# Second attention: a second part of the softmax normalisation made by ScalarE

## The chip, the cores and the metric

The kernel runs on one core of one Trainium2 chip. The core has TensorE (PE in the profile, its weight loads PEld), VectorE (DVE), ScalarE (ACT), GpSimd (POOL) and SyncE (SP), which here only issues transfers. Each engine has a program of its own and takes its instructions in order; they meet by semaphores. The metric is device time in microseconds of one execution.

## The reference, cut to what matters

A chain of six blocks works on x of 4 x 512 tokens by 256: feed-forward with experts, a first attention, the experts again, a gated feed-forward with 2:4 sparsity, the second attention, and that feed-forward again. The change is in the second attention (16 heads of 128, causal, 512 tokens, 4 batches, so 64 heads in all):

```python
q = (x @ wq.T + bq).reshape(b, s, N_HEADS, D_K)      # k and v likewise
q = rope(q); k = rope(k)                             # x * cos + rotated(x) * sin
attn = jnp.einsum('bihd,bjhd->bhij', q, k) / np.sqrt(D_K)
attn = jnp.where(causal[None, None], -jnp.inf, attn)
attn = jax.nn.softmax(attn, axis=-1)
o = jnp.einsum('bhij,bjhd->bihd', attn, v)
return o @ wo.T + bo + residual
```

## The kernel before

All matrix products of the stage work on pairs of a high and a low part: a float32 number is rounded to a short format by ScalarE (`_hi`), and VectorE subtracts that from the number (`_lo`); TensorE then makes three products of the parts (helper lines 61 to 63).

One step of the loop is one head n. The rows of a head's 512 x 512 scores stand in four tiles of 128 queries; being causal, tile i has (i + 1) x 128 columns. They are worked on in three parts (`PARTS`): part 0 is tile 3 (512 columns), part 1 is tiles 2 and 0 (384 and 128 columns), part 2 is tile 1 (256 columns). For each part TensorE makes the scores (`pe_scores`), VectorE the negative maximum of each row (`dve_max`, line 1031), ScalarE the exponential with its sum (`act_exp`, line 1040), and VectorE the inverse of the sum (`dve_norm`, line 1053). The rows are then multiplied by their inverse: part 0 by ScalarE (`act_norm_first`, line 1048), parts 1 and 2 by VectorE (line 1059). In the next step TensorE turns the rows in three groups (`pe_turn`, line 1077, 3 + 4 + 3 transposes), ScalarE and VectorE make the two parts of what was turned (`act_pT`, `dve_pT`), and TensorE multiplies it with the values (`pe_values`, line 1101).

The order of the work is written by hand, a step being software-pipelined over four heads. In step n TensorE does: turns 0 and 1 of head n, the scores of part 0 of head n + 1, turn 2, the scores of part 1, the values of head n, the first half of the projection of head n + 3, the scores of part 2, its other half, the projection out of head n, and the values' projection of a later head. ScalarE does: the three `act_pT`, the exponential of part 0 of head n + 1, the head's output (`act_oT`), the exponential of part 1, the multiply of part 0, the exponential of part 2, the high parts of K and Q of head n + 2 (`take_qk`, line 1930), two copies of the projections of head n + 3 to the tile `raw` (`take_raw`, line 1925, each of which waits until VectorE has read what it overwrites), and the values' high part (`take_values`, line 1934).

`raw` is one buffer. From it SyncE swaps the halves of the partitions by a transfer to `swapped`, GpSimd multiplies that by the sine (line 1999), VectorE multiplies `raw` in place by the cosine (`turn_by`, line 2033), and GpSimd adds the two (line 2003). The projections stand in the two banks in which turns 0 and 1 are made a step later, so each turn waits for its `raw`:

```python
if left > 2:
    pe.wait_ge(s_raw, n * 2 + 5)
core.pe_turn(pe, n, 0)
if left > 2:
    pe.wait_ge(s_raw, n * 2 + 6)
core.pe_turn(pe, n, 1)
```

In even heads the head's output is kept in two parts: VectorE makes the low one (`dve_oT`, line 1146) behind the maximum of part 2, and the projection out waits for it. In odd heads it is not split. In the first batch twelve steps also split the weights of a later pair of heads: ScalarE the high part (line 1917), VectorE the low part (`split`, line 2026) between the two products with the cosine. At the end of a batch (every 16 heads) the next batch's input is turned, and VectorE adds the result to x.

The first attention uses the same class `Core` with `first_by_act` off, so that VectorE makes all its multiplies.

Of the kernel before, what the change touches and what calls it, by code (L numbers as in the profile page):

```python
# [17 lines left out]
ACT = mybir.ActivationFunctionType  # L18
# [962 lines left out]
class Core:  # L981
# [59 lines left out]
                                  accum_out=self.sum[:, i:i + 1])  # L1041
        last.then_inc(self.exp, 1)

    def act_norm_first(self, act, n):

        act.wait_ge(self.inverted, n * 3 + 1)
        (i,) = self.PARTS[0]
        act.activation(self.row(i), self.row(i), ACT.Copy, scale=self.inv[:, i:i + 1]).then_inc(self.normed_act, 1)

    def dve_norm(self, dve, n, part):  # L1050
        dve.wait_ge(self.exp, n * 3 + part + 1)
        for i in self.PARTS[part]:
            last = dve.reciprocal(self.inv[:, i:i + 1], self.sum[:, i:i + 1])
        last.then_inc(self.inverted, 1)
        if part == 0 and self.first_by_act:
            return
        dve.wait_ge(self.inverted, n * 3 + part + 1)
        for i in self.PARTS[part]:
            last = dve.tensor_scalar(self.row(i), self.row(i), self.inv[:, i:i + 1], None, ALU.mult)
        last.then_inc(self.normed, 1)  # L1060
# [5 lines left out]
    def pe_turn(self, pe, n, part):  # L1066
        if self.first_by_act:
            if part == 0:
                pe.wait_ge(self.normed_act, n + 1)
            if part < 2:  # L1070
                pe.wait_ge(self.normed, n * 2 + 1 + part)
        elif part < 2:
            pe.wait_ge(self.normed, n * 3 + 2 + part)
        for j in self.TURNS[part][0]:
            col = TURN_AT[TB - j]
            for i in range(j, TB):
                last = pe.transpose(self.turn_bank[part][:, col + (i - j) * P:col + (i - j + 1) * P],  # L1077
                                    self.row(i)[:, j * P:(j + 1) * P], self.c.ident[:])
        last.then_inc(self.turned, 1)
# [674 lines left out]
def mha(nc, c, name, a, weights, following, ln, after):  # L1754
# [3 lines left out]
    scale = DK ** -0.5  # L1758
    with ExitStack() as outer:
# [28 lines left out]
        core = Core(nc, ctx, name + "_core", c, DK, values, kT, qT, [c.bank[2], c.bank[3], c.bank[4]], first_by_act=True)  # L1788
# [13 lines left out]
        with nc.Block() as block:  # L1802
# [111 lines left out]
            @block.scalar  # L1914
            def _(act):
                def split(p, i):
                    act.activation(piece_of(w_hi, p, i), piece_of(nat, p, i), ACT.Copy).then_inc(s_w_hi, 1)

                def take_raw(n, head, earlier=True):

                    for i in range(2):
                        act.wait_ge(s_proj, n * 2 + i + 1)
                        if earlier:
                            act.wait_ge(s_qk_lo, n * 2 + i - 1)
                        act.activation(raw[:, i, :], qk_bank[i][:], ACT.Identity, bias=bias_of[i][:, head:head + 1], scale=1.0).then_inc(s_raw, 1)

                def take_qk(n):
                    for i, (dst, by) in enumerate(((kT, scale), (qT, 1.0))):
                        act.wait_ge(s_rot, n * 2 + i + 1)
                        act.activation(dst[0][:], raw[:, i, :], ACT.Copy, scale=by).then_inc(s_qk_hi, 1)  # L1930

                def take_values(job, of, i):
                    act.wait_ge(s_v, job + 1)
                    act.activation(v[of][0][:, 2 * i:2 * i + 2, :], v_bank[:].rearrange("p (t d) -> p t d", t=2), ACT.Copy).then_inc(s_v_hi, 1)

                def normal(b, rows):
                    ln.act_normal(act, b, lambda t: xn[:, t, :], rows)

                weights.wait(act, "0")
                for i in range(2):  # L1940
                    split(0, i)
                if not ln.ahead:
                    normal(0, lambda t: c.x[:, t, :])
                act.wait_ge(s_columns, 16)
                x.act(act, 0)
                take_raw(0, 0, False)
                for i in range(2):
                    take_values(i, 0, i)
                weights.wait(act, "1")
                for i in range(2):  # L1950
                    split(1, i)
                take_qk(0)
                take_raw(1, 1)
                for part in range(3):
                    core.act_exp(act, 0, part)
                core.act_norm_first(act, 0)
                for p in range(2, PAIRS):
                    weights.wait(act, str(p))
                take_qk(1)
                take_raw(2, 2)  # L1960

                def step(n, b, head, pair, u, tail, first, last):
                    left = H - tail if last and tail is not None else H
                    core.act_pT(act, n, 0)
                    core.act_pT(act, n, 1)
                    core.act_pT(act, n, 2)
                    if first and tail is None:
                        split(pair(4), u % 2)
                    if left > 1:
                        core.act_exp(act, n + 1, 0)  # L1970
                    core.act_oT(act, n, bv[:, head(0):head(0) + 1], split=u % 2 == 0)
                    if tail == H - 3 and not last:
                        x.act(act, b + 1)
                    if left > 1:
                        core.act_exp(act, n + 1, 1)
                        core.act_norm_first(act, n + 1)
                        core.act_exp(act, n + 1, 2)
                    if left > 2:
                        take_qk(n + 2)
                    if left > 3:  # L1980
                        take_raw(n + 3, head(3))
                    if tail == H - 4:
                        take_values(n + 2, 1, 0)
                        take_values(n + 3, 1, 1)
                    elif tail != H - 3 and left > 2:
                        take_values(n + 2, (u // 2 + 1) % 2, u % 2)
                    if tail == H - 4 and not last:
                        normal(b + 1, lambda t: at(c.x, (b + 1) * TB + t))
                    if tail == H - 2 and last and after:
                        after.act_first(act, x.turned)  # L1990

                mha_heads(act, step)

            @block.gpsimd
# [28 lines left out]
            def _(dve):  # L2023
# [61 lines left out]
                def step(n, b, head, pair, u, tail, first, last):  # L2085
# [17 lines left out]
                        x.dve(dve, b + 1)  # L2103
                    if left > 1:
                        core.dve_max(dve, n + 1, 2)
                    if u % 2 == 0:
                        core.dve_oT(dve, n, bv[:, head(0):head(0) + 1])
                    if left > 2:
                        low_qk(n + 2)
                    if left > 1:  # L2110
                        core.dve_norm(dve, n + 1, 1)
                        core.dve_norm(dve, n + 1, 2)
                    if tail == H - 1:
                        dve.wait_ge(core.y_done, b + 1)
# [143 lines left out]
```

## Time and profile before

| | us |
|---|---|
| median of 3 runs | 2317.65 (2315.13 to 2327.41) |
| the profiled execution, its own time | 2323.22 |
| its span in the trace | 2321.5 |
| busy in the span: PE, PEld | 2119.4, 1884.0 |
| busy in the span: DVE, ACT, POOL | 1634.4, 1310.9, 748.0 |

The loop of the second attention runs from 1361.8 us of the span (the first transposes of head 0) to about 2130 us. In the timelines a row has its start, its duration, engine, line, operation, output and inputs, shape and count; in brackets the idle time of the engine ahead of it and what ended that. In the list of waits a row has who waited for whom, the sum, the number of times and the longest.

### The profile page before, as it was taken

What the parts mean: (1) busy time and instruction counts of PE and PEld (TensorE: products, weight loads), DVE (VectorE), ACT (ScalarE), POOL (GpSimd) and SP (SyncE); (2) the same over time, 40 slices, a digit from 0 to 9 for tenths busy, and PEclk for the clock granted to TensorE, in tenths of its full rate; (3) what the DMA queues carried; (4) which work ended last, traced back from release to release, by engine and by line L of the source; (5) the groups of instructions that cost most, each with busy time, mean ns of one, the idle gap of its engine ahead of it and who ended that gap; (6) DMA issues with size and microseconds to landing.
All of it is one profiled execution on the core that took longest, in us unless ns stands there. A gap on an engine that the chain in (4) does not pass through costs nothing. (4 is left out here: it accounts for less than half of the span.)

```text
span 2321.5 us, 38124 instructions
## 1 busy us (share of the span) xinstructions
PE 2119.4 (91%) x13024; PEld 1884.0 (81%) x13024; DVE 1634.4 (70%) x3505; ACT 1310.9 (56%) x2941; POOL 748.0 (32%) x715
## 2 busy tenths in 40 slices
PE   7999979999999988999889679989998999996896
PEld 6888869889898977888778568878987988885686
DVE  6555558888887887545488578867776777775785
ACT  5333367767676765333344357666766766775442
POOL 3100042222222313000045345444444444442444
PEclk9999989999999998999999879999999999998898
DMA  4000030000000002000200211111211221222001
GB/s 187 1 1 0 14 124 12 1 12 0 11 0 0 1 0 102 1 0 1 91 1 0 73 33 40 46 37 46 46 46 39 46 55 38 46 46 73 1 1 36
DMA packets 36872, 76.03 MB, mean 33 GB/s; under 512 B 10467, under 2 KB 14565, under 8 KB 34021
## 3 DMA queue, kind: packets, MB, share of 16 engines
q1 hardware_dynamic: 36740, 74.33, 11.1%
q8 instruction: 76, 1.25, 0.2%
q14 instruction: 56, 0.45, 0.1%
HBM read 34.99 MB, written 2.10 MB: 16 GB/s over the span
## 5 line engine op out<-in xcount | busy, mean ns | idle before, releaser
L1999 POOL TENSOR_TENSOR mha_swapped<-mha_swapped,mha_sin 128x512 f32<-128x512 f32 x128 | 166.4, 1308 | 340.4 <-DMA mha_swapped<-mha_raw 339.7
L471 ACT ACTIVATE moe_silu<-bank 128x512 f32<-128x512 f32 x112 | 66.9, 597 | 318.0 <-PE bank L63 318.0
L2003 POOL TENSOR_TENSOR mha_raw<-mha_raw,mha_swapped 128x512 f32<-128x512 f32 x128 | 191.0, 1509 | 91.7 <-DVE mha_raw L2033 91.7
L564 DVE TENSOR_TENSOR moe_h<-moe_silu,bank 128x512 f32<-128x512 f32 x112 | 77.1, 688 | 201.6 <-ACT moe_silu L471 194.2
L200 POOL TENSOR_TENSOR ln_rstd<-ln_var_eps,minus_half 128x4 f32<-128x4 f32 x24 | 28.0, 1167 | 520.2 <-DVE ln_var_eps L195 520.2
L61 PE MATMUL bank<-moe_xT_hi,moe_w_hi 128*128 128x512 f32 x448 | 179.8, 401 | 2.8 <-DVE moe_xT_lo L254 2.8
L63 PE MATMUL bank<-moe_xT_hi,moe_lo 128*128 128x512 f32 x448 | 180.2, 402 | 0.0
L62 PE MATMUL bank<-moe_xT_lo,moe_w_hi 128*128 128x512 f32 x448 | 180.1, 402 | 0.0
L1518 POOL TENSOR_TENSOR mla_q_sin<-mla_q,mla_sin 128x128 f32<-128x128 f32 x128 | 56.3, 460 | 355.0 <-ACT mla_q L1426 355.0
L1040 ACT ACTIVATE mla_core_p<-bank,mla_core_neg_max 128x512 f32<-128x512 f32 (+3 forms) x256 | 134.3, 527 | 54.3 <-DVE mla_core_neg_max L1031 54.2
L1040 ACT ACTIVATE mha_core_p<-bank,mha_core_neg_max 128x512 f32<-128x512 f32 (+3 forms) x256 | 133.4, 526 | 54.4 <-DVE mha_core_neg_max L1031 52.1
L1031 DVE TENSOR_REDUCE mha_core_neg_max<-bank 128x1 f32<-128x512 f32 (+3 forms) x256 | 118.3, 483 | 59.6 <-PE bank L1025 59.3
L1091 DVE TENSOR_TENSOR mla_core_pT_lo<-bank,mla_core_pT_hi 128x384 fp32r<-128x384 f32 (+1 forms) x192 | 114.5, 599 | 56.8 <-ACT mla_core_pT_hi L1085 56.3
L1085 ACT ACTIVATE mla_core_pT_hi<-bank 128x384 fp32r<-128x384 f32 (+1 forms) x192 | 100.9, 526 | 94.7 <-PE bank L1077 94.7
L851 POOL TENSOR_TENSOR ffn_h_lo<-ffn_h,ffn_h_hi 128x512 fp32r<-128x512 f32 x64 | 102.5, 1633 | 131.4 <-ACT ffn_h_hi L798 131.4
L61 PE MATMUL bank<-moe_w_hi,moe_h_hi 128*128 128x256 f32 x448 | 128.1, 286 | 9.9 <-DVE moe_h_lo L574 9.9
L1031 DVE TENSOR_REDUCE mla_core_neg_max<-bank 128x1 f32<-128x512 f32 (+3 forms) x256 | 118.3, 483 | 17.4 <-PE bank L1025 10.5
L62 PE MATMUL bank<-moe_lo,moe_h_hi 128*128 128x256 f32 x448 | 126.7, 283 | 0.0
L63 PE MATMUL bank<-moe_w_hi,moe_h_lo 128*128 128x256 f32 x448 | 126.4, 282 | 0.0
L1085 ACT ACTIVATE mha_core_pT_hi<-bank 128x384 fp32r<-128x384 f32 (+1 forms) x192 | 94.9, 527 | 52.1 <-PE bank L1077 51.2
L1091 DVE TENSOR_TENSOR mha_core_pT_lo<-bank,mha_core_pT_hi 128x384 fp32r<-128x384 f32 (+1 forms) x192 | 109.4, 593 | 16.7 <-ACT mha_core_pT_hi L1085 16.0
L61 PE MATMUL bank<-mha_xT_hi,mha_w_hi 128*128 128x512 f32 x256 | 108.5, 424 | 13.0 <-DVE mha_lo L2026 7.7
(268 smaller groups left out, 7672.9 us busy)
## 6 DMA issues: line engine op xcount, KB each, us to landing
mha_swapped<-mha_raw SPq DMA_DIRECT2D x256, 128.0 KB, 2.3
mha_nat_nat<-in_L_attn_pairs SPq DMA_DIRECT2D x8, 1024.0 KB, 9.5
moe_nat<-in_L_ffn_tiles SPq DMA_DIRECT2D x4, 1536.0 KB, 12.7
moe_nat<-in_L_ffn_tiles SPq DMA_DIRECT2D x4, 1152.0 KB, 9.4
mla_batch<-mla_down SPq DMA_DIRECT2D x4, 640.0 KB, 3.2
x<-in_L_attn_hidden_states SPq DMA_DIRECT2D x4, 512.0 KB, 7.5
mla_nat_o<-in_L_attn_o SPq DMA_DIRECT2D x1, 2048.0 KB, 9.5
ffn_nat_g<-in_L_ffn_w_gate SPq DMA_DIRECT2D x4, 512.0 KB, 9.5
```

Of the source, the lines that this page charges most:

```text
L61: pe.matmul(out, w[0], x[0], start=start, stop=False, skip_group_check=True)
L62: pe.matmul(out, w[0], x[1], start=False, stop=False, skip_group_check=True)
L63: return pe.matmul(out, w[1], x[0], start=False, stop=stop, skip_group_check=True)
L471: act.activation(silu[n % 2][:], g_bank[n % 2][:], ACT.Silu).then_inc(s_silu, 1)
L564: dve.tensor_tensor(h[n % 2][:], silu[n % 2][:], u_bank[n % 2][:], ALU.mult).then_inc(s_h, 1)
L851: pool.tensor_tensor(hs[q][1][:, j, :], h[q][:, j, :], hs[q][0][:, j, :].bitcast(F32), ALU.subtract).then_inc(s_lo, 1)
L1031: last = dve.tensor_reduce(self.neg_max[:, i:i + 1], self.score(i), AX_X, ALU.max, negate=True)
L1040: last = act.activation(self.row(i), self.score(i), ACT.Exp, bias=self.neg_max[:, i:i + 1], scale=1.0, accum_out=self.sum[:, i:i + 1])
L1085: act.activation(self.pT[0][:, col:col + width], self.turn_bank[part][:, 0:width], ACT.Copy).then_inc(self.pT_act, 1)
L1091: dve.tensor_tensor(self.pT[1][:, col:col + width], self.turn_bank[part][:, 0:width], self.pT[0][:, col:col + width].bitcast(F32), ALU.sub ...
L1999: pool.tensor_tensor(swapped[:, i, :], swapped[:, i, :], sin[:], ALU.mult).then_inc(s_sin, 1)
L2003: pool.tensor_tensor(raw[:, i, :], raw[:, i, :], swapped[:, i, :], ALU.add).then_inc(s_rot, 1)
```

## The change

ScalarE also multiplies the rows of part 1 (384 and 128 columns) by their inverse, behind the exponential of part 2. VectorE makes for parts 0 and 1 the inverses only; those of part 1 stand now right behind the maximum of part 2, ahead of the head output's low part and of the low parts of K and Q. The multiply of part 2 stays with VectorE and in its place. TensorE's first turn waits for both of ScalarE's multiplies, its second turn for VectorE's.

```diff
-    def act_norm_first(self, act, n):
+    def act_norm(self, act, n, part):
-        act.wait_ge(self.inverted, n * 3 + 1)
-        (i,) = self.PARTS[0]
-        act.activation(self.row(i), self.row(i), ACT.Copy, scale=self.inv[:, i:i + 1]).then_inc(self.normed_act, 1)
+        act.wait_ge(self.inverted, n * 3 + part + 1)
+        for i in self.PARTS[part]:
+            last = act.activation(self.row(i), self.row(i), ACT.Copy, scale=self.inv[:, i:i + 1])
+        last.then_inc(self.normed_act, 1)
...
-        if part == 0 and self.first_by_act:
+        if part < 2 and self.first_by_act:
             return
...
             if part == 0:
-                pe.wait_ge(self.normed_act, n + 1)
-            if part < 2:
-                pe.wait_ge(self.normed, n * 2 + 1 + part)
+                pe.wait_ge(self.normed_act, n * 2 + 2)
+            if part == 1:
+                pe.wait_ge(self.normed, n + 1)
...
                 for part in range(3):
                     core.act_exp(act, 0, part)
-                core.act_norm_first(act, 0)
+                for part in range(2):
+                    core.act_norm(act, 0, part)
...
                         core.act_exp(act, n + 1, 1)
-                        core.act_norm_first(act, n + 1)
+                        core.act_norm(act, n + 1, 0)
                         core.act_exp(act, n + 1, 2)
+                        core.act_norm(act, n + 1, 1)
...
                         core.dve_max(dve, n + 1, 2)
+                        core.dve_norm(dve, n + 1, 1)
                     if u % 2 == 0:
                         core.dve_oT(dve, n, bv[:, head(0):head(0) + 1])
                     if left > 2:
                         low_qk(n + 2)
                     if left > 1:
-                        core.dve_norm(dve, n + 1, 1)
                         core.dve_norm(dve, n + 1, 2)
```

## Rows read from the trace of the kernel before

**Rows 1.** The profile's page, its first line: the span.

```profile
span 2321.5 us, 38124 instructions
```

**Rows 2.** Busy time by stretch: start:end, length, then PE, PEld, DVE, ACT, POOL.

```profile
1393.00:1441.00 48.00, 44.01 (x275) 38.76 (x274) 40.62 (x82) 33.45 (x74) 23.40 (x16) 1.00 0.17 38
1595.00:1685.00 90.00, 90.00 (x580) 81.60 (x579) 65.27 (x157) 64.34 (x147) 43.84 (x32) 1.00 0.22 51
```

**Rows 3.** Groups by shape, 1350 to 2130 us: count, busy us, mean ns, idle ahead.

```profile
L1048 ACT ACTIVATE mha_core_p<-mha_core_p,mha_core_inv 128x512 f32<-128x512 f32 x64 | 46.6, 729 | 1.4 <-DVE mha_core_inv L1053 1.4
...
L1040 ACT ACTIVATE mha_core_p<-bank,mha_core_neg_max 128x384 f32<-128x384 f32 x64 | 36.7, 573 | 0.0
...
L1059 DVE TENSOR_SCALAR mha_core_p<-mha_core_p,mha_core_inv 128x384 f32<-128x384 f32 x64 | 26.9, 421 | 2.3
...
L1040 ACT ACTIVATE mha_core_p<-bank,mha_core_neg_max 128x128 f32<-128x128 f32 x64 | 23.6, 369 | 0.0
...
L1059 DVE TENSOR_SCALAR mha_core_p<-mha_core_p,mha_core_inv 128x128 f32<-128x128 f32 x64 | 18.0, 281 | 0.0
```

**Rows 4.** The list of waits, 1350 to 2130 us.

```profile
PEld bank L61 <- DVE mha_core_oT_lo L1146: 10.9, 32, 1.9
...
PE bank L1077 <- DVE mha_core_p L1059: 7.5, 6, 2.7
...
ACT mha_qT_hi L1930 <- POOL mha_raw L2003: 5.2, 10, 0.6
```

**Rows 5.** Timeline of TensorE's weight loads, an even head and the next.

```profile
1661.51 0.79 PEld L1077 LDWEIGHTS bank<-ident,mha_core_p 128*128 128x128 f32 x7
...
1669.60 0.19 PEld L61 LDWEIGHTS bank<-mha_w_hi,mha_core_oT_hi 128*128 128x128 f32 x1 [0.17 <-DVE mha_core_oT_lo L1146]
...
1672.45 0.79 PEld L1077 LDWEIGHTS bank<-ident,mha_core_p 128*128 128x128 f32 x7
...
1683.68 0.35 PEld L1077 LDWEIGHTS bank<-ident,mha_core_p 128*128 128x128 f32 x3
```

**Rows 6.** Timeline of ScalarE, the same even head.

```profile
1669.39 0.62 ACT L1930 ACTIVATE mha_kT_hi<-mha_raw 128x512 fp32r<-128x512 f32 x1
1669.91 0.62 ACT L1930 ACTIVATE mha_qT_hi<-mha_raw 128x512 fp32r<-128x512 f32 x1
1670.77 1.35 ACT L1925 ACTIVATE mha_raw<-bank,mha_columns 128x512 f32<-128x512 f32 x2 [0.24 <-DVE mha_kT_lo L2037]
```

**Rows 7.** Timeline of VectorE, the same even head (first row: head before).

```profile
1660.27 0.62 DVE L1059 TENSOR_SCALAR mha_core_p<-mha_core_p,mha_core_inv 128x384 f32<-128x384 f32 x2
...
1665.84 0.68 DVE L2033 TENSOR_TENSOR mha_raw<-mha_raw,mha_cos 128x512 f32<-128x512 f32 x1
1666.44 0.15 DVE L1053 RECIPROCAL mha_core_inv<-mha_core_sum 128x1 f32<-128x1 f32 x1
1666.51 0.67 DVE L2033 TENSOR_TENSOR mha_raw<-mha_raw,mha_cos 128x512 f32<-128x512 f32 x1
1668.46 0.42 DVE L1031 TENSOR_REDUCE mha_core_neg_max<-bank 128x1 f32<-128x256 f32 x1 [1.28 <-PE bank L1025]
```

**Rows 8.** Timeline of GpSimd, the same even head.

```profile
1663.14 2.56 POOL L1999 TENSOR_TENSOR mha_swapped<-mha_swapped,mha_sin 128x512 f32<-128x512 f32 x2 [4.75 <-DMA mha_swapped<-mha_raw]
```

**Rows 9.** Timeline of a head whose swap landed late, 1630 to 1634 us.

```profile
1630.83 2.53 POOL L1999 TENSOR_TENSOR mha_swapped<-mha_swapped,mha_sin 128x512 f32<-128x512 f32 x2 [5.60 <-DMA mha_swapped<-mha_raw]
...
1632.42 1.49 DVE L2033 TENSOR_TENSOR mha_raw<-mha_raw,mha_cos 128x512 f32<-128x512 f32 x1
```

**Rows 10.** Timeline of two heads of the first batch, 1422 to 1435 us.

```profile
1422.74 1.71 DVE L2033 TENSOR_TENSOR mha_raw<-mha_raw,mha_cos 128x512 f32<-128x512 f32 x1
...
1425.50 0.19 PEld L61 LDWEIGHTS bank<-mha_w_hi,mha_core_oT_hi 128*128 128x128 f32 x1 [0.84 <-DVE mha_core_oT_lo L1146]
...
1434.51 0.19 PEld L61 LDWEIGHTS bank<-mha_xT_hi,mha_w_hi 128*128 128x128 f32 x1 [1.38 <-DVE mha_lo L2026]
```

## The prediction

> **What bounds the kernel now.** I read the span first [rows 1], then the engines' shares by stretch inside the second attention [rows 2]. Only that stage is touched: some 770 us, 64 heads. In its later batches TensorE is busy all of the time and VectorE, ScalarE and GpSimd are not (90.00 of 90 us against 65, 64 and 44), so a step there is as long as TensorE's work. In the first batch, where VectorE also splits weights, TensorE idles 4 of 48 us and VectorE is the fullest after it. The list of waits then says what TensorE waits for in the stage [rows 4]: the low part of the head output (32 times, 10.9 us at the weight loads), the normalised rows (7.5 us in 6 times, heads where something came late). Last come the timelines of one even head of the steady part, engine by engine [rows 5 to 8], to see how much each chain has to spare at the point where TensorE needs it. The reader is to see there that the chains end within tenths of a microsecond of TensorE's arrival.
>
> **The price of the moved operation.** ScalarE's multiply over 512 columns takes 0.729 us; its exponentials over 384 and 128 take 0.573 and 0.369, that is 0.80 ns a column [rows 3]. So the multiplies over 384 and 128 columns are 0.627 and 0.423 us. Neighbours on ScalarE overlap by 0.10 (an instruction of 0.62 at 1669.39, the next at 1669.91) [rows 6], which leaves 0.53 + 0.32 = 0.85 us on ScalarE's queue. Bounds: 0.74 if they cost what the exponentials cost, 1.05 if nothing overlaps. I take 0.85, being the nearest row (the same operation). VectorE loses 0.421 + 0.281 [rows 3], about 0.53 with its overlap.
>
> **What VectorE's relief gives.** The two multiplies stood behind the low parts of K and Q, which wait for ScalarE's high parts. Those now come 0.85 later, so the last multiply (256 columns) is ready at about the same time as before: 0.85 later, 0.53 for the multiplies and 0.2 to 0.25 for the two inverses and their wait earlier. Behind it VectorE idled until the values arrive. So the gain of the removal is nothing in a steady head, because ScalarE's delay eats it. The Trainium skill ("SBUF — State Buffer", Who interferes with whom) says that a VectorE tensor_scalar between SBUF tensors can take the port pair that GpSimd needs; by that rule removing two of them frees GpSimd. Here they run at 1660.27 [rows 7], in the middle of 4.75 us in which GpSimd waits for a transfer [rows 8], so by the rows it gives nothing; only by the rule would it be up to 0.5 us of GpSimd's time a head.
>
> **What is queued behind the multiply on ScalarE.** The high parts of K and Q, then the two copies of the projections to raw (which wait for the low parts of VectorE), then the values. All move by 0.85. Three things hang on raw:
>
> (a) TensorE's second group of transposes, which overwrites the bank that the second raw is read from. The raws end at 1670.77 + 1.35 = 1672.12; the seven transposes begin at 1672.45, 0.11 apart, the second group at 1672.79 [rows 5, 6]. With 0.85 the raw ends at 1672.97, and with the 0.05 that a signal takes TensorE is held 0.23. An odd head is 0.29 longer for TensorE (11.23 against 10.94 [rows 5]), so it arrives that much later, and 0.85 just fits.
>
> (b) The inverses themselves: two reciprocals now stand ahead of the low part of the head output on VectorE, in even heads. A reciprocal's successor starts 0.07 later [rows 7], so that part ends 0.14 later, and TensorE's weight load already waits 0.17 for it [rows 5]. Lower bound nothing (in most of the 32 heads only the weight load waits, the matmul behind it runs on), upper 0.14; I take 0.14, since load and matmul stand at the edge. (a) and (b) don't add: TensorE, 0.14 late from (b), is held only 0.09 more by (a), and half of that goes into the wait for the low values that follows. So 0.18 per even head, for 24 even heads after the first batch: 4.3 us (bounds 3.4 with 0.14, 5.5 with 0.23).
>
> (c) The half swap (a DMA), GpSimd's product with the sine, and VectorE's product with the cosine, in place on raw. GpSimd's two products run from 1663.14 to 1665.70 [rows 8]; VectorE's first product starts at 1665.84 and takes 0.68 [rows 7]. Where GpSimd's products ran later (1630.83 to 1633.36) VectorE's, started at 1632.42, took 1.49 and ended 0.55 after them [rows 9]: the two exclude each other. With raw 0.85 later GpSimd ends at 1666.55, and VectorE's first product is stretched to end at 1667.10 instead of 1666.52: 0.6 late. The named section of the Trainium skill has it so: a VectorE instruction with two SBUF inputs and a GpSimd instruction that reads SBUF block each other, the first one for its whole length. The trace agrees by the 1.49. In a steady head this is hidden: VectorE idles 1.28 ahead of the third maximum [rows 7], which leaves 0.7. In the first batch it isn't. There the split follows that product, and in odd heads TensorE waits 1.38 for it; in even heads the second product, blocked already (1.71), and the third maximum follow, and the head output's low part, for which TensorE waits 0.84 [rows 10]. Each of these waits grows by 0.6, in even heads by 0.6 + 0.14. Of the twelve heads with a split I count eight; in the first two and in two more, where a late transfer disturbs the order, I take nothing, with a microsecond either way. 8 x 0.6 + 4 x 0.14 = 5.4 us.
>
> **The rest.** At the turn of a batch (three times) TensorE waits for VectorE's multiplies [rows 4]; those waits go over to raw, 0.25 longer: 0.8. Ten times the high Q waits for GpSimd, 5.2 us in all [rows 4]; there the swap was late, and now VectorE's product is caught by GpSimd's more often: I take 0.3 each, 3 us (nothing to 8). Ahead of the loop VectorE's relief lies on the path (0.65 less), at the last head ScalarE's 0.85 does: 0.2. The first attention runs unchanged.
>
> Sum: 4.3 + 5.4 + 0.8 + 3.0 + 0.2 = 13.7 us. The profiled execution's own time is 2323.2, which makes 2336.9; that execution lies 5.6 above the median of the runs, 2317.65, so for a median I forecast 2331, 0.6% slower. About 0.5% (11.6 us) is what a measurement of this kernel can tell from no change, and the forecast lies at that edge.
>
> **The rivals.** Hidden: TensorE's matmuls run on over the delayed weight loads, (a) and (b) vanish, and the first batch's splits find GpSimd's late products out of their way, as VectorE then gets the port first. For it: the wait for the head output shows 32 times at the loads but little at the matmuls; against: the first batch's waits are several times longer than any such cover. Time: 0 to 5 us more, 2318 to 2323.
>
> The chain through ScalarE becomes the bound in every head: third maximum, exponential, multiply, K, low K, raws, transposes. For it: (a) misses by 0.23 in even heads at 0.85, and at 1.05 misses in both kinds (0.43 and 0.14). It decides once the multiplies cost more than 0.91, where odd heads miss too. Time: 30 pairs of heads by 0.43 + 0.14 = 17, with the first batch and the rest 26: 2344.
>
> Faster: TensorE's waits for VectorE's multiplies (7.5) and the high Q's for GpSimd (5.2) [rows 4] go, since Q is asked for 0.85 later and the first rows no longer need VectorE, while raw still comes in time. It decides if the multiplies cost less than 0.6 on ScalarE, below my lower bound, or if raw doesn't hold the transposes. Time: 2317.65 - 12.7 = 2305 at the best, 2312 with half of it.
>
> **The numbers.** Forecast 0.50, hidden 0.24, ScalarE's chain 0.16, faster 0.10. The range goes from 2316 to 2344: below it lies most of the faster case, above it the worse half of ScalarE's. Slower by over 0.5% (above 2329.2): ScalarE's chain and about two thirds of the forecast, 0.49. Within: the rest of the forecast (0.17), hidden (0.24) and half of faster (0.06), 0.47. Faster by over 0.5%: 0.04.
>
> **What would show it.** ScalarE's multiplies over 384 and 128 columns at 0.63 and 0.42 us, 64 each. VectorE's first product with the cosine in the steady heads near 1.25 us instead of 0.68, with the third maximum still waiting for TensorE. In the first batch, longer waits of TensorE for the split and for the head output's low part. A period of a pair of heads in the later batches of 22.3 to 22.4 us instead of 22.17 (10.94 and 11.23). A wait of the transposes for raw in even heads; none for VectorE's multiplies. The forecast is wrong if raw comes in time, if VectorE's stretched product makes the third maximum late in steady heads too (then slower than all this), or if the order in the first batch turns over.

## The result, and the profile after

The changed kernel takes 2333.43 us (median of 10 runs, 2329.41 to 2336.64) against 2317.99 us of the kernel before on the same chip (10 runs): a ratio of 1.0066, 95% interval 1.0055 to 1.0078, that is 15.4 us slower. The changed kernel's own profiled execution took 2333.64 us.

The page's first line, for [rows 1]:

```profile
span 2331.9 us, 38090 instructions
```

Busy time in the two stretches of [rows 2]; the columns are the stretch, its length, PE, PEld, DVE, ACT, POOL:

```profile
1393.00:1441.00 48.00, 42.34 (x264) 37.14 (x263) 38.03 (x71) 35.21 (x81) 23.10 (x16) 1.00 0.16 36
1595.00:1685.00 90.00, 89.21 (x569) 79.98 (x568) 64.59 (x140) 69.17 (x160) 44.24 (x32) 1.00 0.21 48
```

In the first batch TensorE now idles 5.7 of 48 us, where it idled 4.0. In the later batches 0.8 of 90 us are lost, all of it in two waits for ScalarE's copies to raw in heads of 12.00 and 11.44 us, where others take 11.23 and 11.05. That isn't what the change costs in a steady head: in a second execution of the changed kernel the same stretch has no idle time of TensorE,

```profile
1595.00:1685.00 90.00, 90.00 (x576) 80.97 (x575) 64.61 (x142) 70.26 (x165) 44.75 (x33) 1.00 0.21 48
```

and the tenth of a microsecond that an even head loses (below) doesn't show as idle time. ScalarE, which got the work, has some 20 us free there.

The groups by shape, 1350 to 2150 us: count, busy us, mean ns, idle ahead. Two of the three are the new multiplies [rows 3]; the first is VectorE's product with the cosine, which the edit doesn't touch (126 products, as before, when their mean was 869 ns):

```profile
L2036 DVE TENSOR_TENSOR mha_raw<-mha_raw,mha_cos 128x512 f32<-128x512 f32 x126 | 137.7, 1095 | 0.3 <-DMA mha_swapped<-mha_raw 0.2
...
L1048 ACT ACTIVATE mha_core_p<-mha_core_p,mha_core_inv 128x384 f32<-128x384 f32 x64 | 38.7, 605 | 0.0
...
L1048 ACT ACTIVATE mha_core_p<-mha_core_p,mha_core_inv 128x128 f32<-128x128 f32 x64 | 25.0, 391 | 0.0
```

The list of waits of the same stretch (us in total, times, longest), for [rows 4]:

```profile
PEld bank L61 <- DVE mha_core_oT_lo L1147: 18.7, 32, 2.3
...
PEld bank L61 <- DVE mha_lo L2029: 12.4, 6, 3.4
...
PE bank L1078 <- ACT mha_raw L1926: 9.3, 10, 2.3
...
ACT mha_qT_hi L1931 <- POOL mha_raw L2006: 3.0, 8, 0.6
PE bank L1078 <- DVE mha_core_p L1060: 1.8, 1, 1.8
```

The wait of TensorE for VectorE's normalised rows has all but gone (7.5 to 1.8 us), and its wait for ScalarE's copies to raw has grown by about as much; before, it was:

```profile
PE bank L1077 <- ACT mha_raw L1925: 2.6, 1, 2.6
```

The wait for the low part of the head output grew from 10.9 to 18.7 us, with the same count.

Timeline of TensorE's weight loads in an even head of the steady part and the next, for [rows 5]; the sevens are the transposes that begin a head:

```profile
1668.26 0.79 PEld L1078 LDWEIGHTS bank<-ident,mha_core_p 128*128 128x128 f32 x7
...
1676.47 0.19 PEld L61 LDWEIGHTS bank<-mha_w_hi,mha_core_oT_hi 128*128 128x128 f32 x1 [0.29 <-DVE mha_core_oT_lo L1147]
...
1679.31 0.83 PEld L1078 LDWEIGHTS bank<-ident,mha_core_p 128*128 128x128 f32 x7
...
1690.55 0.79 PEld L1078 LDWEIGHTS bank<-ident,mha_core_p 128*128 128x128 f32 x7
```

The even head takes 11.05 us (10.94 before), the odd one 11.24 (11.23). ScalarE, VectorE and GpSimd in that head, one fence each, for [rows 6], [rows 7] and [rows 8]:

```profile
1676.14 0.90 ACT L1048 ACTIVATE mha_core_p<-mha_core_p,mha_core_inv 128x384 f32<-128x384 f32 x2
1676.94 0.62 ACT L1931 ACTIVATE mha_kT_hi<-mha_raw 128x512 fp32r<-128x512 f32 x1
...
1678.32 1.35 ACT L1926 ACTIVATE mha_raw<-bank,mha_columns 128x512 f32<-128x512 f32 x2 [0.24 <-DVE mha_kT_lo L2040]
```

```profile
1672.59 1.22 DVE L2036 TENSOR_TENSOR mha_raw<-mha_raw,mha_cos 128x512 f32<-128x512 f32 x1
...
1673.80 0.67 DVE L2036 TENSOR_TENSOR mha_raw<-mha_raw,mha_cos 128x512 f32<-128x512 f32 x1
1675.21 0.42 DVE L1031 TENSOR_REDUCE mha_core_neg_max<-bank 128x1 f32<-128x256 f32 x1 [0.75 <-PE bank L1025]
1675.56 0.21 DVE L1054 RECIPROCAL mha_core_inv<-mha_core_sum 128x1 f32<-128x1 f32 x2
1675.69 0.73 DVE L1147 SCALAR_TENSOR_TENSOR mha_core_oT_lo<-bank,mha_columns,mha_core_oT_hi 128x512 fp32r<-128x512 f32 x1
```

```profile
1670.68 2.57 POOL L2002 TENSOR_TENSOR mha_swapped<-mha_swapped,mha_sin 128x512 f32<-128x512 f32 x2 [4.87 <-DMA mha_swapped<-mha_raw]
```

The two multiplies hold ScalarE 0.80 us (1676.14 to 1676.94). Counted from the head's first transposes, the second raw ends at 11.41 where it ended at 10.61, and in the next head GpSimd's products start at 2.42 where they started at 1.63: the whole 0.8 arrives there. GpSimd's products now end at 1673.25, after VectorE has begun its own at 1672.59: that one takes 1.22 us instead of 0.68 and ends 0.56 after them. The third maximum still waits 0.75 for TensorE (1.28 before), so here the loss is covered.

VectorE in two heads of the first batch, for [rows 10], and TensorE's weight loads there:

```profile
1420.19 1.25 DVE L2036 TENSOR_TENSOR mha_raw<-mha_raw,mha_cos 128x512 f32<-128x512 f32 x1
1421.37 1.08 DVE L2029 TENSOR_TENSOR mha_lo<-mha_nat_nat,mha_w_hi 128x896 fp32r<-128x896 f32 x1
...
1422.44 1.72 DVE L2036 TENSOR_TENSOR mha_raw<-mha_raw,mha_cos 128x512 f32<-128x512 f32 x1
```

```profile
1425.32 0.19 PEld L61 LDWEIGHTS bank<-mha_w_hi,mha_core_oT_hi 128*128 128x128 f32 x1 [1.53 <-DVE mha_core_oT_lo L1147]
...
1434.99 0.19 PEld L61 LDWEIGHTS bank<-mha_xT_hi,mha_w_hi 128*128 128x128 f32 x1 [2.04 <-DVE mha_lo L2029]
```

Here it isn't covered: TensorE's two waits are 1.53 and 2.04 where they were 0.84 and 1.38. This pair of heads (first transposes of the even one to those of the next even one) takes 25.54 us; it took 24.16.

Where the time went, from the first transposes of one head to those of another, in us. Two profiled executions of each kernel (the second ones are of the experiments below):

```
heads       before          after           mean difference
0 to 2      29.63  28.99    28.99  28.86    -0.4
2 to 12    127.04 123.20   132.10 133.00    +7.4
12 to 16    54.48  54.70    55.72  55.85    +1.2
16 to 32   191.08 191.80   194.53 192.64    +2.1
32 to 48   192.96 194.50   195.71 192.85    +0.6
48 to 61   147.69 147.62   148.36 148.68    +0.9
61 to 63    20.15  20.20    20.78  21.21    +0.8
```

Over half lies in the first batch. An unchanged kernel moves by up to 3.8 us in one of these stages from one execution to the next, so the small differences are sums of tenths and not each of them a reading. The differences add to 12.6 us, where the medians differ by 15.4. The rest can't be placed from these profiles: what lies outside heads 0 to 63, which the edit hardly touches, took 1558.5 and 1548.6 us in the two executions of the kernel before, and 1555.7 and 1552.6 in those of the changed one.

### The profile page after: what moved, and what is told of

Read it like the earlier page. It is cut to its first block and busy times, and to the rows that moved or that the text cites. A ratio compares the mean times of both kernels' runs of the same rounds, so it can differ in the third digit from the quotient of the medians.

```text
span 2331.9 us, 38090 instructions
## 1 busy us (share of the span) xinstructions
PE 2124.0 (91%) x13024; PEld 1883.2 (81%) x13024; DVE 1619.8 (69%) x3377; ACT 1357.7 (58%) x3069; POOL 748.0 (32%) x715
## 3 DMA queue, kind: packets, MB, share of 16 engines
q8 instruction: 76, 1.25, 0.2%
## 5 line engine op out<-in xcount | busy, mean ns | idle before, releaser
L2036 DVE TENSOR_TENSOR mha_raw<-mha_raw,mha_cos 128x512 f32<-128x512 f32 x128 | 141.1, 1105 | 9.3 <-DMA mha_swapped<-mha_raw 9.2
L1031 DVE TENSOR_REDUCE mla_core_neg_max<-bank 128x1 f32<-128x512 f32 (+3 forms) x256 | 118.4, 484 | 15.5 <-PE bank L1025 8.8
L61 PE MATMUL bank<-mha_xT_hi,mha_w_hi 128*128 128x512 f32 x256 | 108.6, 424 | 15.5 <-DVE mha_lo L2029 10.5
```

What stands on the lines that cost most here:

```text
L61: pe.matmul(out, w[0], x[0], start=start, stop=False, skip_group_check=True)
L1031: last = dve.tensor_reduce(self.neg_max[:, i:i + 1], self.score(i), AX_X, ALU.max, negate=True)
L2036: dve.tensor_tensor(raw[:, i, :], raw[:, i, :], cos[:], ALU.mult).then_inc(s_cos, 1)
```

## The experiments

Theory: ScalarE's 0.80 us delays the copies to raw, so the half swap and GpSimd's product come later and lie on VectorE's product with the cosine. That makes VectorE late in the first batch; in the steady heads the inverses and raw together cost a tenth. Rivals: the inverses ahead of the head output's low part are what costs; or raw holds the transposes everywhere; or relieving VectorE is itself a loss or a gain. Ratios are to the kernel before on the same chip, with 95% intervals.

**The inverses earlier.** In the changed kernel they go ahead of the third maximum.

```diff
-                        core.dve_max(dve, n + 1, 2)
                         core.dve_norm(dve, n + 1, 1)
+                        core.dve_max(dve, n + 1, 2)
```

> The changed kernel with the two inverses of part 1 made ahead of the third maximum instead of behind it. VectorE is idle there in a steady head, so the head output's low part is no longer 0.14 us late. Theory (three small delays: the inverses, raw at the transposes, GpSimd's products against VectorE's): the even heads of the later batches fall from 11.05 us towards 10.97 (raw still holds the transposes a little), the first batch stays as it is since VectorE has no idle time there; about 2331 us against 2333 for the change. Rival (ScalarE's queue alone sets the period): even heads stay at 11.05, 2333 us.

2329.76 us, ratio 1.0051 (1.0030 to 1.0072). TensorE's weight loads in the even head:

```profile
1675.25 0.19 PEld L61 LDWEIGHTS bank<-mha_w_hi,mha_core_oT_hi 128*128 128x128 f32 x1 [0.17 <-DVE mha_core_oT_lo L1147]
...
1678.10 0.35 PEld L1078 LDWEIGHTS bank<-ident,mha_core_p 128*128 128x128 f32 x3
1678.61 0.42 PEld L1078 LDWEIGHTS bank<-ident,mha_core_p 128*128 128x128 f32 x4 [0.16 <-ACT mha_raw L1926]
```

The wait for the head output is 0.17 again, as in [rows 5], but now the second group of transposes waits 0.16 for raw. The even head takes 10.94, the odd one 11.29 (the change: 11.05 and 11.24), so a pair gains 0.06. The inverses and raw stand in for each other, as the prediction had it (an even head gains 0.11, the odd one loses 0.06 to raw); the inverses are not where the 15 us are, and the first batch shows no gain (12.31 us for its even head, 12.29 in the change). Between this kernel's time and the change's the intervals overlap.

**The multiplies behind Q and K.** In the changed kernel ScalarE makes them after the high parts.

```diff
                         core.act_exp(act, n + 1, 2)
-                        core.act_norm(act, n + 1, 1)
                     if left > 2:
                         take_qk(n + 2)
+                    if left > 1:
+                        core.act_norm(act, n + 1, 1)
```

> The changed kernel with ScalarE's multiplies of part 1 moved behind the high parts of K and Q, where ScalarE idles 0.24 us for VectorE. Raw is then some 0.5 us later than in the kernel before instead of 0.8, with the same work on ScalarE. Theory (lateness of raw is what costs): transposes no longer held by raw, VectorE's first product with the cosine 0.3 us shorter than in the change, the first batch's waits 0.3 shorter each; 2327 to 2330 us. Rival (the amount of work on ScalarE is what costs): 2333 us as in the change.

2331.23 us, 1.0053 (1.0032 to 1.0074): in sum hardly better than the change, and a miss. In the first batch it did what the theory said. Counted from the even head's first transposes, GpSimd's products start 0.39 later than in the kernel before, where the change has 0.77, and the product and TensorE's waits of the same two heads lie between those of the two kernels:

```profile
1421.98 0.86 DVE L2037 TENSOR_TENSOR mha_raw<-mha_raw,mha_cos 128x512 f32<-128x512 f32 x1
```

```profile
1426.72 0.19 PEld L61 LDWEIGHTS bank<-mha_w_hi,mha_core_oT_hi 128*128 128x128 f32 x1 [1.12 <-DVE mha_core_oT_lo L1147]
...
1436.09 0.19 PEld L61 LDWEIGHTS bank<-mha_xT_hi,mha_w_hi 128*128 128x128 f32 x1 [1.74 <-DVE mha_lo L2030]
```

The pair takes 24.83 us (24.16 before, 25.54 in the change). In the later batches the gain is lost again: heads 16 to 61 take 544.1 us in the one execution profiled, 538.6 and 534.2 in the change's two. K comes earlier by the multiplies' time there, but the list of waits shows what holds Q:

```profile
ACT mha_qT_hi L1931 <- POOL mha_raw L2007: 18.2, 38, 0.6
PEld bank L1078 <- ACT mha_raw L1926: 11.8, 24, 3.2
```

GpSimd's sums, themselves delayed by VectorE's stretched product (1.45 us in a steady even head), hold the high part of Q in 38 heads (8 in the change), and with the multiplies behind it raw is late once more, 24 times at the weight loads (13 in the change): in a steady even head it ends 11.46 after the first transposes, no earlier than in the change (11.41).

**Without the multiplies.** The changed kernel, with the second part left unnormalised: neither engine multiplies its 384 and 128 columns (that part of the computation is left out). TensorE waits for the first part alone.

```diff
-                pe.wait_ge(self.normed_act, n * 2 + 2)
+                pe.wait_ge(self.normed_act, n + 1)
...
-                for part in range(2):
-                    core.act_norm(act, 0, part)
+                core.act_norm(act, 0, 0)
...
                         core.act_exp(act, n + 1, 2)
-                        core.act_norm(act, n + 1, 1)
```

> The changed kernel without any multiply of part 1: the rows of tiles 2 and 0 stay without their inverse (left out of the computation), the inverses stay where the change has them. Raw then comes when it came in the kernel before. Theory: the first batch's longer waits, the hold of the transposes by raw and most of the late swaps' cost go; what is left is 0.1 to 0.14 us in 32 even heads, 2319 to 2322 us. Rival (the inverses ahead of the head output are the main cost): 2328 us or more.

2314.41 us, 0.9979 (0.9966 to 0.9992), that is 5 us under the kernel before, where the change is 15.4 above it: ScalarE's two multiplies cost 20 us. Expected was a kernel a little slower than the one before (2319 to 2322), so both theory and rival missed. The weight loads in the same two heads of the first batch:

```profile
1423.88 0.19 PEld L61 LDWEIGHTS bank<-mha_w_hi,mha_core_oT_hi 128*128 128x128 f32 x1 [0.96 <-DVE mha_core_oT_lo L1147]
...
1432.79 0.19 PEld L61 LDWEIGHTS bank<-mha_xT_hi,mha_w_hi 128*128 128x128 f32 x1 [1.27 <-DVE mha_lo L2027]
```

0.96 and 1.27 instead of 1.53 and 2.04, and the pair takes 24.18 us, as before the change; the steady heads stay at 11.05 and 11.23. The rest of the change (VectorE's two multiplies gone, the inverses earlier) together is worth 5 us, more than I had given it. The profile doesn't show where: heads 0 to 63 take 761.6 us here, and 763.0 and 761.0 in the kernel before.

**One product less on GpSimd.** The changed kernel, with GpSimd's product of the sine with Q left out (the rotation of Q is then not the reference's), so that GpSimd frees the way 1.3 us earlier, while ScalarE keeps its multiplies and raw its delay.

```diff
+                    pool.wait_ge(s_swapped[0], n * 32 + 32)
+                    pool.tensor_tensor(swapped[:, 0, :], swapped[:, 0, :], sin[:], ALU.mult).then_inc(s_sin, 1)
                     for i in range(2):
-                        pool.wait_ge(s_swapped[i], n * 32 + 32)
-                        pool.tensor_tensor(swapped[:, i, :], swapped[:, i, :], sin[:], ALU.mult).then_inc(s_sin, 1)
...
```

> The changed kernel with GpSimd's second product with the sine (Q's) left out of the computation; the sums still wait for both transfers. Raw is as late as in the change, but GpSimd has finished 1.28 us earlier. Theory (VectorE's product with the cosine is blocked while GpSimd multiplies): that product is back at 0.68 us, the first batch's splits and with them TensorE's waits are back near those of the kernel before; 2325 to 2328 us, with even heads of the later batches unchanged at 11.05. Rival (raw's lateness costs only through the transposes): product short or not, 2333 us.

2315.38 us, 0.9982 (0.9970 to 0.9994): 4 us under the kernel before, so 19 better than the change, more than the theory gave it. VectorE and the weight loads in the first batch:

```profile
1414.86 0.68 DVE L2037 TENSOR_TENSOR mha_raw<-mha_raw,mha_cos 128x512 f32<-128x512 f32 x1
1415.46 1.08 DVE L2030 TENSOR_TENSOR mha_lo<-mha_nat_nat,mha_w_hi 128x896 fp32r<-128x896 f32 x1
...
1416.54 1.72 DVE L2037 TENSOR_TENSOR mha_raw<-mha_raw,mha_cos 128x512 f32<-128x512 f32 x1
```

```profile
1419.42 0.19 PEld L61 LDWEIGHTS bank<-mha_w_hi,mha_core_oT_hi 128*128 128x128 f32 x1 [0.95 <-DVE mha_core_oT_lo L1147]
...
1428.32 0.19 PEld L61 LDWEIGHTS bank<-mha_xT_hi,mha_w_hi 128*128 128x128 f32 x1 [1.27 <-DVE mha_lo L2030]
```

The first product takes 0.68 again, TensorE's waits are those of the kernel without multiplies, and the pair takes 24.17 us. So the loss of this pair is the collision of the two engines, which raw's delay brings about. The steady even head stays at 11.05, as it does without the multiplies: its tenth is the inverses'. Part of the 19 us may well have another source, as a shorter GpSimd also helps where a swap came late and ahead of the loop. The kernel before with the same product left out was not run, so how much of the 19 us is not the change's stays open.

**The split first, in the kernel before and in the changed one.** In both, the weight split goes ahead of VectorE's first product in the first batch.

```diff
-                    if left > 2:
-                        turn_by(n + 2, 0)
                     if first and tail is None:
                         split(n + 4, pair(4), u % 2)
+                    if left > 2:
+                        turn_by(n + 2, 0)
```

> The kernel before, with VectorE's split of a weight (first batch, twelve steps) made ahead of its first product with the cosine instead of behind it. GpSimd has by then just finished its products, so the split isn't blocked, and the second product with the cosine follows the first and isn't caught by GpSimd's sum (1.71 us). Theory: odd heads of the first batch lose 0.6 to 0.8 us of waiting for the split, even heads little, since Q then waits for GpSimd; 2313 to 2316 us. Rival (order doesn't matter, VectorE has the same work): no change, 2318 to 2319.

> The changed kernel with the same move of the split. The split itself is then blocked until GpSimd's products end, but it no longer waits for the stretched product too. Theory (the first batch's loss is the split behind a blocked product): the pair of heads there falls from 25.5 to 23.6 us, 2322 to 2327. Rival (the first batch's loss comes down ScalarE's longer queue): 25.5 us and 2333.

The kernel before: 2307.72 us, 0.9952 (0.9935 to 0.9969), 12 us faster than without the move, with the same instructions, and beyond either forecast. The changed one: 2316.93 us, 0.9999 (0.9987 to 1.0011), 16.5 under the change, also more than expected (15.5 by the two ratios). VectorE in the kernel before with this order:

```profile
1416.68 1.08 DVE L2026 TENSOR_TENSOR mha_lo<-mha_nat_nat,mha_w_hi 128x896 fp32r<-128x896 f32 x1
1417.68 0.68 DVE L2033 TENSOR_TENSOR mha_raw<-mha_raw,mha_cos 128x512 f32<-128x512 f32 x1
...
1418.35 0.67 DVE L2033 TENSOR_TENSOR mha_raw<-mha_raw,mha_cos 128x512 f32<-128x512 f32 x1
```

The two products now follow each other, so the second one has begun before GpSimd's sum, released by the first, can start: 0.67 instead of 1.71 [rows 10]. TensorE's waits in the pair fall to 0.17 and 0.76, and heads 2 to 12 take 118.6 us. In the changed kernel the split is the one that GpSimd's late products catch:

```profile
1420.26 1.67 DVE L2029 TENSOR_TENSOR mha_lo<-mha_nat_nat,mha_w_hi 128x896 fp32r<-128x896 f32 x1
1421.85 0.68 DVE L2036 TENSOR_TENSOR mha_raw<-mha_raw,mha_cos 128x512 f32<-128x512 f32 x1
...
1422.52 0.67 DVE L2036 TENSOR_TENSOR mha_raw<-mha_raw,mha_cos 128x512 f32<-128x512 f32 x1
```

1.67 instead of 1.08, waits of 0.50 and 1.28. In this order the change costs 9.2 us (2316.93 less 2307.72; 10.9 by the two ratios, whose intervals leave some 5 us either way).

**The kernel before, again**, for the spread of its stages.

> The kernel before once more, unchanged, for one more profile: how far two executions differ stage by stage where nothing was changed. Both theories: the later batches' steps at 10.94 and 11.23 us; late transfers fall on other heads, so that stages of 16 heads may differ by a microsecond or two.

2311.31 us in one run; the heads of the steady part take 10.94 and 11.23 again, the first batch's heads 2 to 12 take 123.2 us instead of 127.0. The table above has its stages.

**More for ScalarE, nothing taken from VectorE.** The kernel before, with two further multiplies of 384 and 128 columns on ScalarE behind the third exponential (a constant table into an idle tile), in 12 of 16 heads; VectorE keeps all its own.

```diff
                         core.act_exp(act, n + 1, 2)
+                        if tail is None:
+                            spare = xn[:].rearrange("p t d -> p (t d)")
+                            for at_, to in ((0, 3 * P), (3 * P, 4 * P)):
+                                act.activation(spare[:, at_:to], cos[:, at_:to], ACT.Copy, scale=ln_g[:, 0:1])
```

> The kernel before, VectorE's multiplies left where they are, with two multiplies over 384 and 128 columns more on ScalarE behind the third exponential, of a constant table into an idle tile, in 12 of 16 heads. It has ScalarE's delay without VectorE's relief. Theory (the relief is what keeps the last multiply in time): the last multiply is 0.85 later at the transposes, which have 0.14 and 0.43 to spare in odd and even heads; about 0.7 and 0.4 us more per head, 2340 to 2352 us. Rival (the relief gives nothing anywhere): as the change without its inverses ahead, 2328 to 2333.

2336.84 us, 1.0081 (1.0063 to 1.0098): 17 us slower although a quarter of the heads was left alone. That lies between the two forecasts, and in neither. The list of waits:

```profile
PE bank L1077 <- DVE mha_core_p L1059: 16.6, 30, 3.0
...
PEld bank L1077 <- DVE mha_core_p L1059: 12.5, 37, 1.3
```

Without VectorE's relief the last multiply, behind the late low parts, holds the transposes: 30 times at the matmuls, 6 times in [rows 4], and the steady even and odd heads take 11.47 and 11.46, 0.53 and 0.23 longer than before (0.4 and 0.7 were expected). So in a steady head the relief gains nothing below the time before, but it repays most of the delay.

**The split where it is needed, in both kernels.** In odd heads it goes first, in even heads behind the second product.

```diff
+                    if first and tail is None and u % 2:
+                        split(n + 4, pair(4), 1)
                     if left > 2:
                         turn_by(n + 2, 0)
-                    if first and tail is None:
-                        split(n + 4, pair(4), u % 2)
...
                     if left > 2:
                         turn_by(n + 2, 1)
+                    if first and tail is None and u % 2 == 0:
+                        split(n + 4, pair(4), 0)
```

> The kernel before, the split placed by when TensorE needs it: in odd heads ahead of the first product with the cosine (TensorE waits for it in the same step), in even heads behind the second (TensorE needs it a step later). Theory (the first batch's loss is VectorE's and GpSimd's products in each other's way, and which of them TensorE waits for): even steps of the first batch fall to 10.94 us as in the later batches, odd ones to 11.9 or less; 2303 to 2306 us. Rival (VectorE is full in the first batch, so its order beyond the first move gives nothing): as with the split first in every head, 2308 us.

> The changed kernel with the split placed in the same way. Theory: raw is still late, so VectorE's first product is stretched to the end of GpSimd's and everything behind it in even heads ends a quarter of a microsecond late; the first batch costs less than in the change, the later batches the same 0.11 us in even heads; 2312 to 2316 us, so that the change still costs 8 to 10 us against the kernel before in the same order. Rival (the change only lost by the old order of the split): equal to the kernel before in this order, within 3 us.

The kernel before: 2308.68 us, 0.9966 (0.9953 to 0.9979), no better than the split first, as the rival had it; the changed one 2325.23 us, 1.0033 (1.0020 to 1.0046). Both miss what the theory gave. VectorE in the kernel before, in an even head of the first batch:

```profile
1418.22 0.67 DVE L2033 TENSOR_TENSOR mha_raw<-mha_raw,mha_cos 128x512 f32<-128x512 f32 x1
1418.81 2.18 DVE L2026 TENSOR_TENSOR mha_lo<-mha_nat_nat,mha_w_hi 128x896 fp32r<-128x896 f32 x1
```

Behind the second product the split meets GpSimd's sums, and takes 2.18 instead of 1.08. In the changed kernel the first product takes 1.27 there again with the split still behind it, and TensorE waits 1.61 for the head output where it waits 0.89 in the kernel before in this order. The change costs 16.6 us in this order (15.5 by the ratios), as much as in the old one. What the change costs doesn't differ between the three orders by more than the noise, so it isn't shown that the split first makes the move itself cheaper.

**The changed kernel, again.**

> The changed kernel once more, unchanged, on the chip of the two others. Both theories: 2330 to 2336 us; the later batches' steps at 11.05 and 11.23 us, late transfers on other heads than in the first profile.

2333.56 us, 1.0073 (1.0059 to 1.0088). Steady heads 11.05 and 11.23, heads 2 to 12 133.0 us.

## Why the prediction was right, and where its steps were not

The forecast was 2331 us, 0.6% slower; measured are 2333.4 and 0.66%. That ScalarE's multiplies are the cause is shown by the kernel without them (20 us back). That their delay goes over raw and GpSimd to VectorE's product is shown for the first batch: without GpSimd's second product the waits go away while raw stays late, and with the multiplies behind Q and K raw is about half as late and the waits grow about half as much (0.28 and 0.36 for 0.69 and 0.66). The kernel with more multiplies (17 us lost) shows what ScalarE's delay costs, but there VectorE's own last multiply is late too, so it says nothing of raw alone. The single terms stand less well than their sum, and that the sum came so close is in part luck (below).

- **ScalarE's price.** Forecast 0.627 and 0.423, together 0.85 on the queue; measured 0.605, 0.391 and 0.80. The Trainium skill ("ScalarE: Activation LUTs", What ACT_TABLE_LOAD costs) gives an activation 186 ns, 0.833 ns a column and some 93 ns for each operand by pointer. The estimate from that with one such operand, the inverse, is 0.599 and 0.386; the trace agrees to 6 ns.
- **(a) and (b), the steady even head.** Forecast 0.18, measured 0.11 (11.05 against 10.94), so 2.6 us in 24 heads and not 4.3. Term (b) came as forecast: the wait for the head output grew by 0.12 (forecast 0.14). The second group of transposes starts 0.41 behind the first instead of 0.32, that is 0.09, but all of it and not half goes into later waits (the odd head that begins so takes 11.24); without the multiplies, and so without raw's delay, the head takes 11.05 as well, so the inverses alone set it. Odd heads lost nothing, as forecast (11.24 against 11.23), and moving the inverses away brought raw's wait out, as forecast.
- **(c), the collision.** The product at 1.22 to 1.45 us in place of 0.68 (forecast 1.25); the waits longer by 0.69 in the even head (forecast 0.74) and 0.66 in the odd one (0.6). In the heads read these are the forecast's sizes; heads 2 to 12 lost 7.4 us between the means of two executions each, against 5.4, and 5 to 10 between single ones. That the loss in these heads is the collision is shown by leaving out one of GpSimd's products, which takes the stretch and the waits away and leaves raw's delay.
- **Late swaps, batch turns and the ends.** The waits for VectorE's rows did go over to raw (7.5 to 1.8 for the rows, 2.6 to 9.3 for raw). From head 12 on the two pairs of profiles differ by 5.6 us, 2.6 of them the even heads' and 0.8 the last heads' (forecast 0.85), which leaves 2.2 for late swaps and turns, where 3.8 was forecast: inside the spread of a stage, and not settled. The high Q, where a part of it was to be lost, waits less than before (5.2 to 3.0). The 0.65 us less ahead of the loop wasn't there (0.1); the first two heads gained 0.4 instead.
- **"The relief gives nothing."** This step failed as a price of the whole kernel. It held in a steady head, where the periods without the multiplies are 11.05 and 11.23; with ScalarE's delay but without the relief they are 11.47 and 11.46. But with ScalarE's multiplies out, the rest of the change, with the inverses' 2.6 us in it, still gains 5 us (1.9 to 7.9 by the interval). In the same terms the forecast had the rest lose 3.3 us (28 times 0.14 for the inverses in (b) and (c), less 0.65 for the start) and the multiplies cost the other 10.4 of its 13.7. Measured are 5 gained and 20 lost: two errors of some 10 and 8 us, each with 3 to 4 us either way, that all but cancel, which is luck. The first batch explains some 2 us of the 10 (7.4 in place of 5.4); where the other 8 and the gain lie, no run shows.
- **The rivals.** "Hidden" fell, as the stretched product did delay the first batch. "ScalarE's chain in every head" needed multiplies over 0.91 us; they took 0.80, and odd heads show no wait. "Faster" did get its two waits down (7.5 to 1.8, and 5.2 to 3.0 for the high Q), but its condition, that raw still comes in time, was not met.

## What to carry to other kernels

A move to an engine with idle time is priced by what is queued behind it there and by where that work then lands: here 0.80 us on a ScalarE that was idle over a quarter of the time pushed a transfer, that transfer pushed GpSimd, and GpSimd fell on a VectorE product in the next step. Before taking work away from a full engine, look at which of its instructions run beside GpSimd, and try their order: the same instructions in another order gave 12 us here, where the move lost 15. A gain is to be looked for with the steady heads and the first batch apart, as the same collision is free in the one and costs some 0.7 us a head in the other.

## What the runs showed of the hardware that was not expected

A VectorE product caught by GpSimd ends 0.54 to 0.56 us after GpSimd's running instruction, however early it started (the products took 1.22, 1.25, 1.45 and 1.72 us), a little less than its own free 0.68. So it waits for that instruction, and isn't slowed in proportion. The Trainium skill ("SBUF — State Buffer", Who interferes with whom) has it that the engine which issued first keeps the port for its whole instruction and the other one is blocked; the trace agrees, and shows the blocking go both ways in one chain. GpSimd in the first batch of the changed kernel, beside VectorE's rows there:

```profile
1421.59 2.02 POOL L2006 TENSOR_TENSOR mha_raw<-mha_raw,mha_swapped 128x512 f32<-128x512 f32 x1 [0.69 <-DVE mha_raw L2036]
...
1424.30 1.26 POOL L2006 TENSOR_TENSOR mha_raw<-mha_raw,mha_swapped 128x512 f32<-128x512 f32 x1 [0.70 <-DVE mha_raw L2036]
```

Its first sum starts in the middle of the split (1421.37 to 1422.45), takes 2.02 us where the next takes 1.26, and ends at 1423.61; VectorE's second product, started at 1422.44, can only end at 1424.16, 0.55 later. Here one instruction between the two products costs a microsecond (1.72 for 0.67), and two products back to back cost none. The first batch of an unchanged kernel also differed by 3.8 us between two executions (127.0 and 123.2), more than any steady stage did.
